# Attention's block transposes on two more engines, and another PSUM bank for one feature chunk of the graph convolution

**Trace summary.** One profiled execution on the slowest core, in us unless ns is written; L12 is line 12 of the kernel. 1 busy time (PEld: TensorE's weight loads), 2 busy tenths in 40 slices (PEclk: granted clock), 3 DMA queues, 4 the chain that ended last, 5 costly groups with the idle time before them and its releaser, 6 DMA issues.

```text
span 2335.2 us, 55151 instructions
## 1 busy us (share of the span) xinstructions
PE 2305.9 (99%) x19258; PEld 2120.7 (91%) x19258; DVE 1811.3 (78%) x4502; ACT 1510.3 (65%) x3431; POOL 996.6 (43%) x1055
## 2 busy tenths in 40 slices
PE   9999999999999999998999999999999999999998
PEld 7888888888888888887999999999999999999998
DVE  6777787777777887777778778687787786877867
ACT  5889999888899998887434444444444444444443
POOL 3222333123223322230446555555574655655655
PEclk9999999999999999999999999999999999999999
DMA  7456656655566566563313021121120211202101
GB/s 202 105 143 157 168 150 151 150 135 128 139 159 168 148 152 152 135 151 91 109 28 85 9 63 49 33 58 37 39 73 8 77 37 30 83 12 59 53 15 34
DMA packets 228145, 220.41 MB, mean 94 GB/s; under 512 B 122912, under 2 KB 168480, under 8 KB 227872
## 3 DMA queue, kind: packets, MB, share of 16 engines
q1 hardware_dynamic: 226272, 215.64, 36.6%
q10 hardware_dynamic: 1600, 1.25, 0.3%
HBM read 78.39 MB, written 25.17 MB: 44 GB/s over the span
## 4 chain that ended last, share of the span: by engine, by line
PE 48%; DVE 3%; issue 1%; DMA 0%; POOL 0%; DVEq 0%; SPq 0%; POOLq 0%
PE b_ps_rows L1266 13%; PE b_ps_mixed L1266 12%; PE b_ps_mixed L1298 12%; PE ps_scores_or_u L39 8%; PE b_ps_t L1242 1%; PE b_ps_t L1279 1%; PE ps_scores_or_u L1256 1%; DVE x_or_mixed L1544 1%; DVE z_or_y L1579 1%; DVE b_bn_m L1551 1%; DMA z_or_y<-in_L_gnn_Wr_dram 0%; DVE h_lo L1473 0%; DVE h_lo L1469 0%; DVE b_mv_m L1556 0%; PE b_ps_mixed L1228 0%
## 5 line engine op out<-in xcount | busy, mean ns | idle before, releaser
L683 ACT ACTIVATE probs_or_u<-probs_or_u,a_neg_max 128x512 f32<-128x512 f32 x768 | 554.6, 724 | 54.4 <-DVE a_neg_max L851 41.4
L522 PE MATMUL a_ps_probs_t<-ident,probs_or_u 128*128 128x128 f32 x3072 | 461.9, 273 | 3.7 <-ACT a_probs_t L676 2.0
L522 PEld LDWEIGHTS a_ps_probs_t<-ident,probs_or_u 128*128 128x128 f32 x3072 | 370.1, 140 | 87.0 <-issue 16.6
L676 ACT ACTIVATE a_probs_t<-a_ps_probs_t 128x512 f32<-128x512 f32 x592 | 351.1, 593 | 66.2 <-PE a_ps_probs_t L522 65.9
L1171 POOL TENSOR_TENSOR b_rows<-b_full,b_rows 128x384 fp32r<-128x384 f32 x256 | 267.8, 1049 | 229.1 <-ACT b_rows L1365 229.1
L1365 ACT ACTIVATE b_rows<-b_full 128x384 fp32r<-128x384 f32 x256 | 134.2, 524 | 325.1 <-DVE b_full L1520 324.6
L511 PE MATMUL ps_scores_or_u<-a_stack 128*128 128x512 f32 x764 | 335.1, 439 | 1.4 <-DVE a_neg_max L851 1.2
L851 DVE CUSTOM_DVE_ANT_0 probs_or_u<-ps_scores_or_u,neg_adj_or_x 128x512 f32<-128x512 f32 x384 | 261.2, 686 | 90.9 <-PE ps_scores_or_u L511 79.6
L851 DVE CUSTOM_DVE_ANT_0 probs_or_u<-ps_scores_or_u,a_neg_adj_odd 128x512 f32<-128x512 f32 x384 | 261.0, 686 | 81.9 <-PE ps_scores_or_u L511 80.2
L410 POOL TENSOR_TENSOR x_or_mixed<-x_or_mixed,x_res_or_z 128x384 f32<-128x384 f32 x60 | 61.0, 1017 | 452.5 <-DVE x_or_mixed L800 452.5
L1298 PE MATMUL b_ps_mixed<-b_rows,b_at 128*128 128x384 f32 x1152 | 241.8, 340 | 0.0
(11 more groups left out here) (170 smaller groups left out, 5932.7 us busy)
## 6 DMA issues: line engine op xcount, KB each, us to landing
a_stack<-qk_or_adj SPq DMA_DIRECT2D x752, 128.0 KB, 2.6
adj_or_delta<-in_adj_dram SPq DMA_DIRECT2D x16, 1024.0 KB, 9.5
qk_or_adj<-in_adj_dram SPq DMA_DIRECT2D x16, 1024.0 KB, 5.5
x_res_or_z<-in_x_dram SPq DMA_DIRECT2D x16, 768.0 KB, 5.3
x_dram<-x_or_mixed SPq DMA_DIRECT2D x64, 192.0 KB, 2.5
probs_or_u<-adj_or_delta SPq DMA_DIRECT2D x384, 32.0 KB, 2.0
out_dram<-z_or_y SPq DMA_DIRECT2D x64, 192.0 KB, 2.2
x_or_own<-in_x_dram SPq DMA_DIRECT2D x15, 768.0 KB, 6.7
```

The costliest lines, as they stand in the source:

```text
L522: last = nc.tensor.transpose(ps_probs_t[u % 2][:, cols(k)], probs[:, u % 4, cols(k)], ident[:, :])
L676: act.activation(probs_t[:, u % RING, :, :], ps_probs_t[u % 2][:, :].rearrange("p (k q) -> p k q", k=R), ACT.Copy).then_inc(pt_by_act, 1)
L683: act.activation(probs[:, n % 4, :], probs[:, n % 4, :], ACT.Exp, scale=-1.0, bias=neg_max[:, n:n + 1], accum_out=row_sum[:, par, r, h:h + ...
```

**Old kernel.**

| | us |
|---|---|
| median of three runs (range) | 2336.05 (2334.65 to 2338.49) |
| the profiled execution: its own time | 2337.03 |
| its span in the trace | 2335.2 |
| busy in the span: TensorE, VectorE, ScalarE, GpSimd | 2305.9, 1811.3, 1510.3, 996.6 |
| busy in 400 to 600 us (attention): TensorE, VectorE, ScalarE, GpSimd | 199.80, 158.18, 179.79, 55.29 |
| busy in 1400 to 1700 us (convolution): the same | 298.56, 233.93, 134.86, 169.52 |

**Reference program.**

```python
h = relu(layernorm(x))                              # x: (16, 512, 384), adj: (16, 512, 512)
q, k, v = split_heads(h @ Wq + bq), split_heads(h @ Wk + bk), split_heads(h @ Wv + bv)
scores = q @ k.T / sqrt(32) + beta * adj            # per graph and head, 512 x 512
scores = where(adj > 0, scores, -9e15)
x = x + merge_heads(softmax(scores) @ v)            # attention
h = relu(layernorm(x))
for wl, bl, ws, bs, wr, br, g, b in layers:         # twice
    delta = softmax(h @ h.T / sqrt(384)) * adj
    attn = delta / (rowsum(delta) + 1e-10)
    ctx = upper(attn) @ (h @ wl.T + bl) + diag(attn) * (h @ ws.T + bs) + lower(attn) @ (h @ wr.T + br)
    h = relu(layernorm(ctx) * g + b)
out = x + h
```

**Patch.** Eight of the 48 units (16, 17, 24, 25, 32, 33, 40, 41) are no longer transposed by TensorE. VectorE transposes them within 32x32 tiles into `turned` (space in the tile `x1_sb`), and GpSimd moves the tiles to their places in `probs_t`, 16 moves of 32 partitions by 256 elements for each pair of units, one after the other. VectorE copies 5 units from PSUM instead of 11, ScalarE 35 instead of 37. The product with v follows 13 steps behind instead of 11; it, the projections and the steps of the next graph's normalisation are placed anew. The adjacency matrix of the next graph is loaded earlier, and its masking on GpSimd is split in three. In the convolution, the third feature chunk goes to the bank `ps_rows[0]` and waits for VectorE's read of the projections in it.

```diff
+        DVE_UNITS = [3, 23, 36, 37, 47]
+        HOP_UNITS = [16, 17, 24, 25, 32, 33, 40, 41]
+        HOP_LAG = 3
+        HB = 32
+        MOVES = [(i, (i + d) % HG) for d in (0, 1, 2, 3) for i in range(HG)]
+        turned = x1_sb[:, :, :].rearrange("p r d -> p (r d)")[:, 0:2 * N].rearrange("p (u n) -> p u n", u=2)
...
-        T_LAG, PV_LAG, PV_EVERY = 3, 11, 8
+        T_LAG, PV_LAG, PV_EVERY = 3, 13, 8
...
+            def move_pair(b, k):
+                u = HOP_UNITS[2 * k]
+                pool.wait_ge(blocked, (b * PAIRS + k) * 2 + 2)
+                pool.wait_ge(pv_mm, b * G * R + u // HG - 2)
+                if k == 0 and b < NB - 1:
+                    pool.wait_ge(neg_ready, b + 2)
...
+                for n, (b_in, b_out) in enumerate(MOVES):
+                    pool.wait_ge(moved, (b * PAIRS + k) * len(MOVES) + n)
+                    pool.tensor_copy(probs_t_blocks(u, cols(b_out, HB), b_in),
+                                     turned_blocks(cols(b_in, HB), b_out)).then_inc(moved, 1)
...
# TensorE
-                    if (u >= 0 and cur) or (u < 0 and prev):
+                    if not by_hop(u) and ((u >= 0 and cur) or (u < 0 and prev)):
                         pe.wait_ge(exp_done, b * UN + u + 1)
...
+                            if by_hop(HG * g):
+                                pe.wait_ge(moved, (b * PAIRS + pairs_hopped(HG * g + HG - 1)) * len(MOVES))
...
# VectorE
+                    u = n - HOP_LAG
+                    if cur and u >= 0 and by_hop(u):
+                        k, half = divmod(HOP_UNITS.index(u), 2)
+                        if half == 0:
...
+                            dve.wait_ge(moved, (b * PAIRS + k) * len(MOVES))
+                        dve.wait_ge(exp_done, b * UN + u + 1)
+                        nc.vector.transpose(turned[:, half, :], probs[:, u % 4, :]).then_inc(blocked, 1)
...
# the convolution, TensorE
+        def bank_of_features(c):
+            return ps_t[c] if c < 2 else ps_rows[0]
...
                 if c == 2:
-                    pe.wait_ge(h_lo_ready, e * C + 1)
+                    pe.wait_ge(full_ready, e * len(PRODUCTS) - 1)
                 for r in range(R):
-                    last = nc.tensor.transpose(ps_t[c % 2][:, cols(r)], z[:, r, cols(c)], ident[:, :])
+                    last = nc.tensor.transpose(bank_of_features(c)[:, cols(r)], z[:, r, cols(c)], ident[:, :])
```

More of the change, by code:

```diff
@@ L186, in attention_phase, with by_hop, units_hopped, pairs_hopped @@
         masks_made = sem("a_masks_made")
+        blocked, moved = sem("a_blocked"), sem("a_moved")
         wt_mm, wt_hi, wt_lo = sem("a_wt_mm"), sem("a_wt_hi"), sem("a_wt_lo")
-        DVE_UNITS = [2, 11, 14, 17, 20, 22, 28, 29, 35, 41, 46]
+        DVE_UNITS = [3, 23, 36, 37, 47]
+        HOP_UNITS = [16, 17, 24, 25, 32, 33, 40, 41]
+        PAIRS = len(HOP_UNITS) // 2
+        APART = HOP_UNITS[1] - HOP_UNITS[0]
+        HOP_LAG = 3
+        HB = 32
+        MOVES = [(i, (i + d) % HG) for d in (0, 1, 2, 3) for i in range(HG)]
         def by_dve(u):
             return u % UN in DVE_UNITS
+        def by_hop(u):
+            return u % UN in HOP_UNITS
+        def units_hopped(u):
+            return sum(v <= u for v in HOP_UNITS) - sum(v - UN > u for v in HOP_UNITS)
+        def pairs_hopped(u):
+            return units_hopped(u) // 2
+        def transposed(u):
+            return u + 1 - units_hopped(u)
         def dve_moved(u):
@@ L200, in act_moved, with same_bank_before, bank_of_transposes, turned_blocks @@
         def act_moved(u):
-            return u + 1 - dve_moved(u)
-        ACT_MOVES, DVE_MOVES = act_moved(UN - 1), dve_moved(UN - 1)
+            return transposed(u) - dve_moved(u)
+        ACT_MOVES, DVE_MOVES, TRANSPOSED = act_moved(UN - 1), dve_moved(UN - 1), transposed(UN - 1)
+        def same_bank_before(u):
+            return [v for v in range(u - 6, u) if not by_hop(v)][-2]
+        def bank_of_transposes(u):
+            return (transposed(u) - 1) % 2
+        turned = x1_sb[:, :, :].rearrange("p r d -> p (r d)")[:, 0:2 * N].rearrange("p (u n) -> p u n", u=2)
+        def turned_blocks(parts, block):
+            return turned[parts, :, :].rearrange("p u (k q) -> p u k q", k=R)[:, :, :, cols(block, HB)]
+        def probs_t_blocks(u, parts, block):
+            return probs_t[parts, u % RING:u % RING + APART + 1:APART, :, cols(block, HB)]
         def unit(u):
@@ L209, in attention_phase @@
         PER_HEAD = 16 * len(STACKED)
[L214 to L219, removed]
+        QK_STEPS = {1: [0, 1, 2, 4, 5, 6], 2: [7, 8, 10, 12, 14, 15], 0: [22, 23, 27, 32, 34, 35]}
+        OUT_STEPS = [7, 8, 9, 10]
+        STATS_STEPS, AGGR_STEPS = [0, 0, 6, 7], [6, 7, 7, 11]
+        Z_STEPS = [13, 14, 14, 16]
+        HT_STEPS = [19, 20, 21]
+        V_STEPS = [23, 26, 29, 31, 36, 37, 39, 40, 42, 43, 44, 45]
         WARM_UP = [22, 6]
-        T_LAG, PV_LAG, PV_EVERY = 3, 11, 8
+        T_LAG, PV_LAG, PV_EVERY = 3, 13, 8
         RING = 12
@@ L309, in body @@
                     sp.dma_start(x_res[:, :, :], x_v[b]).then_inc(x_res_in, 16)
[L310 to L313, removed]
                 if cur:
@@ L323, in body @@
                                      ).then_inc(hand_over.adj_loaded, 16)
-                if nxt and c < NB - 1:
-                    sp.wait_ge(z_ready, c * R + R)
-                    sp.dma_start(x_norm[:, :, :], x_v[c + 1]).then_inc(x_in, 16)
                 if nxt:
+                    sp.wait_ge(neg_ready, c + 1)
+                    if c < NB - 1:
+                        sp.sem_inc(settled_sp, 1)
+                        sp.dma_start(adj_raw[:, :, :], adj_v[c + 1]).then_inc(adj_in, 16)
+                        sp.wait_ge(z_ready, c * R + R)
+                        sp.dma_start(x_norm[:, :, :], x_v[c + 1]).then_inc(x_in, 16)
                     sp.wait_ge(scores_mm, b * UN + R * HG)
@@ L336, in _ @@
             stack_first_heads(sp, 0)
+            sp.wait_ge(neg_ready, 1)
+            sp.dma_start(adj_raw[:, :, :], adj_v[1]).then_inc(adj_in, 16)
             walk(sp, body)
@@ L389, in prepare, with mask_adj @@
                     return
+            def mask_adj(c, par):
+                pool.wait_ge(adj_in, c * 16 + 16)
                 pool.wait_ge(shifted, c * UN - UN)
@@ L393, in prepare, with scale_adj @@
                                    ).then_inc(neg_steps, 1)
+            def scale_adj(c):
                 pool.wait_ge(neg_steps, c * 2 + 1)
@@ L397, in prepare, with join_adj @@
                                    ALU.mult, ALU.add).then_inc(neg_steps, 1)
+            def join_adj(c, par):
                 pool.wait_ge(neg_steps, c * 2 + 2)
@@ L400, in prepare @@
                                    ).then_inc(neg_ready, 1)
+            def move_pair(b, k):
+                u = HOP_UNITS[2 * k]
+                pool.wait_ge(blocked, (b * PAIRS + k) * 2 + 2)
+                pool.sem_inc(settled_pool, 1)
+                pool.wait_ge(pv_mm, b * G * R + u // HG - 2)
+                pool.sem_inc(settled_pool, 1)
+                if k == 0 and b < NB - 1:
+                    pool.wait_ge(neg_ready, b + 2)
+                elif k == 0:
+                    pool.wait_ge(rstd_ready, NB + 1)
+                for n, (b_in, b_out) in enumerate(MOVES):
+                    pool.wait_ge(moved, (b * PAIRS + k) * len(MOVES) + n)
+                    pool.tensor_copy(probs_t_blocks(u, cols(b_out, HB), b_in),
+                                     turned_blocks(cols(b_in, HB), b_out)).then_inc(moved, 1)
             def body(b, par, prev, cur, nxt):
+                if nxt:
+                    if prev:
+                        pool.wait_ge(moved, b * PAIRS * len(MOVES))
+                    mask_adj(b + 1, 1 - par)
                 if prev and not cur:
@@ L413, in body @@
                     prepare(b + 1, 1 - par, False)
+                    scale_adj(b + 1)
+                    join_adj(b + 1, 1 - par)
                 elif cur:
                     inverse_deviation(NB)
+                for k in range(PAIRS) if cur else ():
+                    move_pair(b, k)
             prepare(0, 0, True)
@@ L513, in body @@
                     u = n - T_LAG
-                    if (u >= 0 and cur) or (u < 0 and prev):
+                    if not by_hop(u) and ((u >= 0 and cur) or (u < 0 and prev)):
                         pe.wait_ge(exp_done, b * UN + u + 1)
-                        if u >= 2 or prev:
-                            if by_dve(u - 2):
-                                pe.wait_ge(pt_by_dve, b * DVE_MOVES + dve_moved(u - 2))
+                        if transposed(u) > 2 or prev:
+                            if by_dve(same_bank_before(u)):
+                                pe.wait_ge(pt_by_dve, b * DVE_MOVES + dve_moved(same_bank_before(u)))
                             else:
-                                pe.wait_ge(pt_by_act, b * ACT_MOVES + act_moved(u - 2))
+                                pe.wait_ge(pt_by_act, b * ACT_MOVES + act_moved(same_bank_before(u)))
```

(59 more changed lines are left out.)

**After the run.** Change in run time: -0.78%.

| | before | after |
|---|---|---|
| median of three runs, us | 2336.05 | 2318.02 |
| range | 2334.65 to 2338.49 | 2317.66 to 2321.46 |
| ratio to before, 95% interval | | 0.9922 (0.9909 to 0.9936) |
| profiled execution, its span | 2337.03, 2335.2 | 2317.66, 2315.9 |

The kernel became 18 us faster, 0.8%, where 47 us had been forecast. The forecast's direction was right, its size too large by more than a factor of two.

What follows compares the result with a forecast made beforehand. The prediction took TensorE to bound the kernel in both phases. Its sum was 2336 - 50 (transposes removed) + 5 (stalls and first graph) - 2 (convolution) = about 2289 us, range 2270 to 2325.

Steps and rivals of the forecast that it cites:

- The step that failed: Attention: an allowance of 5 us against the saving, for stalls behind GpSimd's moves and behind ScalarE, and for the first graph.
- The removal itself: Attention: leaving out a unit's four transposes on TensorE saves 0.36 to 0.44 us, 46 to 56 us for 16 graphs.
- GpSimd: Attention: a move takes 0.4 to 0.5 us, a pair's 16 some 8 us, just fitting before the next pair.
- VectorE and ScalarE: Attention, per graph: ScalarE falls from 59.9 to 58.7 us, still below the limit; VectorE comes to 54 us, which fits.
- The convolution: Convolution: the freed bank wait, 3.3 us behind one line of h_lo, was given 2 us of saving.
- The other side: Attention: moves of 0.8 us overfill GpSimd, VectorE and TensorE wait, time ends near 2375 us; chance of slower 0.14.

**Why the prediction was right in direction and wrong in size.**

**The main cause.** The change is two things in attention, eight units less for TensorE and a new order of all steps around them, and only the first had a price in the forecast. The new order alone, with all 48 units transposed by TensorE and the new bank in the convolution, took 2359.86 us beside 2337.63 for the kernel before: 22 us more, or about 27 without the 5 that the bank gives. (The order of TensorE's steps, the later product with v and GpSimd's earlier mask are in this number together.) Taking the eight units away within that order is worth 40 us (ratio 1.0094 against 0.9922). 27 lost, 40 won and 5 from the convolution are the 18 that were measured. The eight units were not taken out of the old order by any run, so what they would bring there stays open.

**The step that failed** is "I take off 5 us for stalls behind the moves and behind ScalarE, and for the first graph". It looked for losses in the engines' load. In place of the 5 us the order cost 27, and waits behind the shortened steps about another 10. The loss lay in the order: more steps in a row that hold only a score and four transposes, in which TensorE catches up with the masks, exponentials and copies and waits in fractions of a microsecond, while in other steps it is still the limit. (That the order costs 27 us was tested; which steps cost it is read from the traces.) A regular graph is 1.2 us longer by it (67.94 against 66.74 us), the first one 6.6 us when nothing is taken out, the last 1.4.

**The removal itself** was sized at 0.36 to 0.44 us a unit, 46 to 56 us. For TensorE's own order that was right: with the eight units taken out of the new order, seven of the eight steps became 0.41 to 0.46 us shorter and one 0.14, 3.2 us a graph or 0.40 a unit, 51 us over 16 graphs. What failed is that all of it would come off the time. A regular graph became only 2.5 us shorter: 0.4 us were lost again right behind the first two of the eight steps, where TensorE now had to wait for an exponential, and most of the rest in five uneven graphs, whose cause is open.

**GpSimd** was sized rightly: 394 ns a move and 7.2 us for a pair, forecast 8. With one move in place of sixteen the kernel took 2319.66 us, no less than with all of them.

**VectorE and ScalarE** were given room by their load, and as limits by load they are out: with VectorE's transposes cut to 32 of 512 columns, VectorE's busy time fell by 6% of its load and the graph stayed at 65.1 us. With the row sums left out of the softmax, ScalarE's load fell by 5%, and the kernel became 8 us faster, against 7 for the same in the kernel before. Neither holds the missing 29 us.

**The convolution** was given 2 us and brought 5: with only its third feature chunk in another PSUM bank the kernel took 2332.6 us beside 2338.25. The forecast took one of two lines of waits for `h_lo`, the low part of the features; the trace had 3.3 us behind one and 1.2 behind the other, 4.5 in all, and both go.

**The other side** that was named, moves of 0.8 us on GpSimd that hold the others up, did not come.

The forecast range of 2270 to 2325 us holds the measured 2318, but that is luck of its width: no term of the forecast stood for the cost of the order.

**What to carry to other kernels.**

When a change removes work from the bounding engine and rearranges the rest, the two need separate prices; here the rearranging cost 27 us and the removal won 40. An average of 90% on the next engine hides stretches where it is slower than the first: look for steps in a row that give the bounding engine little to do (0.59 us here against 1.3 for the exponential and the copy of the same unit). To spread projections among them is what this points to; no run here tried it. What a removed instruction is worth, read from start to start in the trace of before, came out rightly in the steps that lost it (0.36 to 0.44 us forecast, 0.41 to 0.46 in seven steps of eight); whether it stays won is decided in the next steps, by whether the bounding engine then has to wait.

**What the runs showed of the hardware.**

After TensorE stood still for 2.43 us in the first graph, its granted clock fell to half, the lower of its two levels (1.2 of 2.4 GHz), for some microseconds; the stretches of the changed kernel:

```profile
40.00:50.00 10.00, 8.23 (x103) 6.41 (x101) 3.79 (x11) 6.60 (x16) 8.38 (x3) 1.00 0.80 177
50.00:52.00 2.00, 1.14 (x6) 1.02 (x6) 2.00 (x6) 1.16 (x3) 0.00 (x0) 0.78 0.83 180
52.00:54.00 2.00, 2.00 (x7) 1.51 (x6) 1.21 (x5) 1.91 (x5) 0.56 (x1) 0.50 0.00 0
54.00:56.00 2.00, 2.00 (x15) 1.71 (x13) 1.77 (x4) 2.00 (x6) 1.92 (x2) 0.86 0.00 0
56.00:58.00 2.00, 1.84 (x13) 1.42 (x11) 1.78 (x7) 2.00 (x7) 2.00 (x1) 1.00 0.44 94
```

A matmul of 512 columns took 0.63 us there instead of 0.40, so a short wait was paid for a second time. The kernel before had 1.00 throughout its first graph from 40 us on. In other traces of the same place TensorE waited 3.6 us (VectorE's transposes cut short) and 3.7 us (all 48 units transposed), and the clock fell to 0.50 as well; with one move in place of sixteen it waited 1.2 us at the longest, and the clock stayed at 1.00.

VectorE's transpose works within 32x32 tiles, which is why the moves are needed at all; the Trainium skill, VectorE: DVE Perf Modes, section "The three transpose paths", states it so, and this kernel's sixteen moves for each pair agree. In time, 128x512 float32 values took 707 ns and 128x32 took 207, and a copy of 32x256 to other partitions 394 ns on GpSimd, against the 0.41 to 0.46 us by which most steps of TensorE became shorter without a unit's four transposes.
